# Expert bias of a mixture-of-experts layer moved from TensorE to VectorE, and two more PSUM slots for attention scores

**Trace summary.** One profiled execution on the slowest core, in us unless ns is written; L12 is line 12 of the kernel. 1 busy time (PEld: TensorE's weight loads), 2 busy tenths in 40 slices (PEclk: granted clock), 3 DMA queues, 4 the chain that ended last, 5 costly groups with the idle time before them and its releaser, 6 DMA issues.

```text
span 4049.0 us, 45673 instructions; the slowest of 8 cores (4045.0 to 4049.0 us)
## 1 busy us (share of the span) xinstructions
PE 3050.5 (75%) x15668; PEld 1347.9 (33%) x15668; DVE 963.2 (24%) x2098; ACT 855.8 (21%) x1354; POOL 28.6 (1%) x55
## 2 busy tenths in 40 slices
PE   2355454545545455838999999999999999999997
PEld 0122222222222222313434444443444434444443
DVE  5222222222222222361022222222212222222221
ACT  0232232223223223002211121211212211121210
POOL 0000000000000000000000000000000000000000
PEclk7555555555555555868999999999999999999998
DMA  2100000000000000040040222204022040222202
GB/s 85 32 1 1 1 1 1 1 1 1 1 1 1 1 1 1 7 78 1 1 84 1 42 42 37 48 1 78 6 42 42 6 79 1 47 37 42 42 1 83
DMA packets 7082, 98.76 MB, mean 24 GB/s; under 512 B 1860, under 2 KB 2260, under 8 KB 2260
## 3 DMA queue, kind: packets, MB, share of 16 engines
q0 software_dynamic: 3984, 77.79, 11.4%
q1 hardware_dynamic: 2884, 18.06, 1.3%
HBM read 165.10 MB, written 8.39 MB: 43 GB/s over the span
## 4 chain that ended last, share of the span: by engine, by line
PE 71%; DVE 12%; issue 7%; ACT 7%; DMA 1%; DVEq 1%; ACTq 0%; SPq 0%; POOL 0%
PE PM L822 25%; PE PM L734 25%; PE PS L429 6%; DVE SMASK L409 4%; ACT PT L414 4%; PE PS L390 4%; ACT PT L400 3%; PE PM L832 2%; DVE AVN L446 2%; PE PTR L453 2%; PE PS L335 2%; PE PS L496 2%; DVE RZ L441 1%; PE PS L351 1%; PE PS L360 1%
## 5 line engine op out<-in xcount | busy, mean ns | idle before, releaser
L822 PE MATMUL PM<-H1G,W 128*128 128x512 bf16 x4608 | 1044.2, 380 | 0.0
L734 PE MATMUL PM<-XLN,W 128*128 128x512 bf16 x4608 | 1017.8, 384 | 0.7 <-DVE WSB L692 0.7
L751 ACT ACTIVATE H1G<-PM,B1C 128x512 bf16<-128x512 f32 x576 | 395.9, 687 | 1714.6 <-PE PM L734 1714.6
L734 PEld LDWEIGHTS PM<-XLN,W 128*128 128x128 bf16 x4608 | 453.1, 99 | 560.0 <-issue 33.7
L822 PEld LDWEIGHTS PM<-H1G,W 128*128 128x128 bf16 x4608 | 429.4, 98 | 541.3 <-issue 59.1
L429 PE MATMUL PS<-VA,PT 128*128 128x65 bf16 x2560 | 176.5, 242 | 349.6 <-ACT PT L414 349.6
L839 DVE TENSOR_TENSOR XRES<-XRES,PM 128x512 f32<-128x512 f32 x288 | 198.1, 688 | 1014.5 <-PE PM L832 1014.5
L800 DVE TENSOR_TENSOR H1G<-H1G,WB 128x512 bf16<-128x512 bf16 x512 | 217.7, 425 | 700.0 <-ACT H1G L751 700.0
L390 PE MATMUL PS<-QT,KT 64*128 64x512 bf16 x640 | 322.3, 600 | 73.0 <-ACT PT L400 72.5
L400 ACT ACTIVATE PT<-PS 128x512 bf16<-128x512 f32 x384 | 208.9, 594 | 566.8 <-PE PS L390 566.3
L453 PE MATMUL PTR<-IDB,AVN 128*64 128x128 bf16 x256 | 69.6, 272 | 321.1 <-DVE AVN L446 321.1
(11 more groups left out here) (99 smaller groups left out, 848.7 us busy)
## 6 DMA issues: line engine op xcount, KB each, us to landing
W<-w1cat POOLq DMA_DIRECT2D x9, 4096.0 KB, 28.4
W<-w2cat POOLq DMA_DIRECT2D x9, 4096.0 KB, 29.1
XRES<-xt SPq DMA_DIRECT2D x8, 1024.0 KB
ot<-XRES SPq DMA_DIRECT2D x8, 1024.0 KB
WRF<-wr_rl POOLq DMA_DIRECT2D x1, 2048.0 KB, 17.0
MASKS<-c_masks SPq DMA_DIRECT2D x1, 1024.0 KB
B1C<-b1col POOLq DMA_DIRECT2D x9, 8.0 KB, 27.6
B2S<-b2row POOLq DMA_DIRECT2D x9, 2.0 KB, 3.1
```

The lines of the kernel that those rows point to most:

```text
L734: lambda e, psv=psv, kc=kc, ht=ht, tt=tt: e.matmul(psv, W1[:, kc * DFF + ht * 128: kc * DFF + (ht + 1) * 128], xln(kc)[:, tt * 512:(tt + 1 ...
L751: lambda e, h1sl=h1sl, psv=psv, e_i=e_i, ht=ht: e.activation(h1sl, psv, AF.Gelu, bias=B1C[:, (e_i % 2) * 16 + ht: (e_i % 2) * 16 + ht + 1]),
L822: lambda e, psv=psv, kc=kc, dtl=dtl, buf=buf: e.matmul(psv, W2[:, kc * D + dtl * 128: kc * D + (dtl + 1) * 128], H1G[:, buf * 8192 + kc * 512:
```

**Starting point.**

| what | before |
|---|---|
| time, median of 2 runs | 4051.92 us (4051.34 to 4052.5) |
| the profiled execution's own time | 4050.54 us |
| its span, slowest core | 4049.0 us (8 cores: 4045.0 to 4049.0) |
| PE busy | 3050.5 us, 75%, 15668 matmuls |
| DVE (VectorE) busy | 963.2 us, 24% |
| ACT (ScalarE) busy | 855.8 us, 21% |
| L832 (b2 matmuls, all 288) | 385 ns each |
| L839 (tile added to XRES), x288 | 198.1 us, 688 ns each |
| 2150 to 2400 us: PE busy, granted clock | 246.02 us of 250, 0.99 |
| 2150 to 2400 us: DVE busy, ACT busy | 53.36 us, 44.00 us |

**Computes.**

```python
x = x + attn(layernorm(x))          # softmax(q k^T / 8 * mask) v, then @ Wr + br
# mask multiplies the scores: masked keys stay in the softmax with exp(0)
flat = layernorm(x)
probs = softmax(flat @ router_w + router_b); weights = top-2 of probs, else 0
shared = gelu(flat @ sw1 + sb1) @ sw2 + sb2
h1 = gelu(einsum('td,edh->teh', flat, rw1) + rb1)
expert_out = einsum('teh,ehd->ted', h1, rw2) + rb2
x = x + shared + einsum('ted,te->td', expert_out, weights)
```

**Modification.**

1. In emit_mm2 the one-row matmul is gone. The bias is loaded as a column per partition (B2C, two buffers, f32) and VectorE adds it: after XRES += PSUM comes XRES = W x b2 + XRES over the same 128 x 512, with W the broadcast routing weights (ones for the shared expert).
2. vx_hist, which was read but never filled, is now filled: the first matmul of an mm2 tile also waits for the addition of the tile two before it.
3. The score blocks rotate through six slots, the fifth and sixth in PS2; V's projection waits for these two too. The wait for the second last exp stays.

```diff
-                slot_free = {r: ("ST", 0) for r in range(4)}
+                slot_free = {r: ("ST", 0) for r in range(6)}
...
-                        w = [ps2_free, ("SV", ln1_done)] if mt == 0 else []
+                        w = ([ps2_free, slot_free[4], slot_free[5],
+                              ("SV", ln1_done)] if mt == 0 else [])
...
-                            slot = rot % 4
+                            slot = rot % 6
                             rot += 1
-                            psv = PS4[:, slot * 512:(slot + 1) * 512]
+                            psv = (PS4[:, slot * 512:(slot + 1) * 512] if slot < 4
+                                   else PS2[:, (slot - 4) * 512:(slot - 3) * 512])
...
-                                       start=(kc == 0), stop=False),
-                                   waits=w)
-                        rhs = (WB[0:1, tt * 512:(tt + 1) * 512] if e_i > 0
-                               else ONES[0:1, 0:512])
-                        tr = P.emit("tensor",
-                               lambda e, psv=psv, dtl=dtl, e_i=e_i, rhs=rhs: e.matmul(
-                                   psv,
-                                   B2S[0:1, dtl * 128:(dtl + 1) * 128],
-                                   rhs, start=False, stop=True),
-                               waits=[("B2S_", gq_b2[e_i])], inc="ST")
+                                       start=(kc == 0), stop=(kc == 15)),
+                                   waits=w,
+                                   inc=("ST" if kc == 15 else None))
+                            if r is not None:
+                                tr = r
                         last_st = tr
+                        wsrc = (WB[:, tt * 512:(tt + 1) * 512] if e_i > 0
+                                else ONES[:, 0:512])
+                        b2ap = B2C[:, (e_i % 2) * 8 + dtl:(e_i % 2) * 8 + dtl + 1]
                         vx = P.emit("vector",
                                lambda e, psv=psv, dtl=dtl, tt=tt: e.tensor_add(
                                    xres(dtl)[:, tt * 512:(tt + 1) * 512],
                                    xres(dtl)[:, tt * 512:(tt + 1) * 512], psv),
                                waits=[("ST", tr)], inc="SV")
+                        vb2 = P.emit("vector",
+                               lambda e, wsrc=wsrc, b2ap=b2ap, dtl=dtl, tt=tt:
+                                   e.scalar_tensor_tensor(
+                                       xres(dtl)[:, tt * 512:(tt + 1) * 512],
+                                       wsrc, b2ap,
+                                       xres(dtl)[:, tt * 512:(tt + 1) * 512],
+                                       ALU.mult, ALU.add),
+                               waits=[("SV", vx), ("B2S_", gq_b2[e_i])], inc="SV")
                         pm2_free[slot] = ("SV", vx)
-                        state["xadd"] = vx
+                        vx_hist.append(vx)
+                        state["xadd"] = vb2
...
-                    b2_free = h1g_free[1]
+                    b2_free = ("SV", state["xadd"])
```

More of the change, by code:

```diff
@@ L83, in build_program @@
     b2row = dt("b2row", [NEXP, 1, D], F32, kind="ExternalInput").ap()
+    b2col_t = dt("b2col_t", [NEXP, 128, 8], F32, kind="ExternalInput").ap()
     c_ones = dt("c_ones", [128, 512], BF16, kind="ExternalInput").ap()
@@ L523, in build_program @@
                 WROW = FE(nc.sbuf_tensor("WROW", [1, T], BF16))
-                B2S = FE(nc.sbuf_tensor("B2S", [1, D], BF16))
+                B2C = FE(nc.sbuf_tensor("B2C", [128, 16], F32))
                 B1C = FE(nc.sbuf_tensor("B1C", [128, 32], F32))
@@ L540, in build_program @@
                 gq_b2 = [P.emit("gpsimd",
-                                lambda e: e.dma_start(out=B2S[0:1, 0:D], in_=b2row[0]),
+                                lambda e: e.dma_start(out=B2C[:, 0:8], in_=b2col_t[0]),
                                 inc="B2S_", inc_n=16)]
@@ L812, in emit_mm2 @@
                         psv = PM2[:, slot * 512:(slot + 1) * 512]
+                        tr = 0
                         for kc in range(16):
@@ L820, in emit_mm2 @@
                                     w.append(("W2S", gq_w2[e_i]))
-                            P.emit("tensor",
+                            r = P.emit("tensor",
                                    lambda e, psv=psv, kc=kc, dtl=dtl, buf=buf: e.matmul(
@@ L895, in build_program @@
                                 lambda e, e_i=e_i: e.dma_start(
-                                    out=B2S[0:1, 0:D],
-                                    in_=b2row[e_i]),
+                                    out=B2C[:, (e_i % 2) * 8:(e_i % 2) * 8 + 8],
+                                    in_=b2col_t[e_i]),
                                 waits=[b2_free], inc="B2S_", inc_n=16))
@@ L1069, in _host_layout @@
                       .reshape(NEXP, 1, D))
+    b2all = np.concatenate([sb2[None], rb2], axis=0)
+    com["b2col_t"] = cc(b2all.reshape(NEXP, 8, 128).transpose(0, 2, 1))
     bf = ml_dtypes.bfloat16
```

**After the run.** Run time went down by 2.3%.

Against the kernel before, run beside it, the changed kernel's time is 0.9769 of before, 95% interval 0.9667 to 0.987; on 4051.89 us (median of the kernel before in these runs) that is about 3958 us. A second and a third series gave 0.970 (0.9635 to 0.9766) and 0.9732 (0.9719 to 0.9745); in the third the median was 3943.47 us against 4052.72 us. The first interval is wide and reaches past 0.98, so that series alone doesn't show a gain of over 2%; the two later ones do. The plain median of the changed kernel's other 11 executions in the first series was as high as 4051.46 us, because in 11 of all 12 the longest core was 54 to 381 us over the usual 3939 us, at a lower mean granted clock; the comparison leaves the most disturbed executions out.

The account below looks back on a forecast made before the run. The expert part was taken as bound by TensorE, busy 246 of 250 us. The sum was 4052 - 121 + 6 = 3937 us, 8 times in 10 between 3918 and 3960 us; faster by over 2% with 0.92.

Parts of the forecast that it names:

- The price of one bias matmul: Expert part, TensorE's queue: each one-row matmul costs 0.42 us of cadence, so removing 288 saves 121 us.
- The rival: Expert part: only a plain matmul's pitch, 0.216 us, comes back; 62 us saved, 6 lost, 3996 us; within 2% had 0.07.
- VectorE's operation hidden within an expert: Within an expert: VectorE's two operations take 1.4 us in a tile of 3.46 us, so the added one is hidden.
- Its cost at the borders between two experts: Broadcast matmuls wait for one VectorE operation more, about 0.7 us x 8, and once at the end: 6 us.
- Six score slots: Attention: slots bring nothing; full score blocks wait for exp, masked ones for a chain of multiplication and exp.
- The newly filled wait: Expert part: the wait for the addition two tiles back is met some 2 us before it is asked.

**Why the prediction was right.**

The prediction was 3937 us, 8 times in 10 between 3918 and 3960 us: 121 us saved by taking 288 matmuls out of TensorE's queue, 6 us added by VectorE's new operation. In the third series, in which no core of the changed kernel was held up, it took 3943.47 us beside 4052.72 us. In the first series the ratio makes it 3958 us, just inside the range. The 6 us or so between 3937 and 3943 us lie in the added term, which was forecast at less than half its size; the width of the range covered it.

In what follows, the usual core of a kernel is the median span of its cores over all executions of a series, without those over 5 us above the middle.

**The main cause.** The kernel is faster because 288 one-row matmuls left TensorE's queue, in a part where TensorE is busy 246 of 250 us. Each took 0.42 us there, and nothing else of the change pays: with the matmul put back into the changed kernel, and all else kept, the usual core went from 3938.4 to 4061.8 us, 123 us, and in a later series from 3940.3 to 4062.4 us, 122 us; both are above the 4048 us of the kernel before. In the trace one PSUM tile of emit_mm2 went from 3.878 to 3.453 us, and 288 x 0.425 us is 122 us again.

**The price of one bias matmul, forecast at 0.42 us from the starts of its neighbours and not from its 0.385 us of duration: right.** The forecast sum was 121 us. The rival, that only the pitch of a plain matmul (0.216 us, 62 us in all) would come back and the time be 3996 us, is refuted by the 3.453 us of a tile, which is 16 x 0.216 and nothing for passing from tile to tile. The Trainium skill, TensorE: Matmul & The Clock Gate, section Back-to-back issue gap, gives N / 2.4 + 2.5 ns for the gap of warm matmuls, about 216 ns at 512 columns; the trace agrees (3.453 / 16 = 0.216 us). The same section calls that the isolated case and puts a sustained stream with weight loads at about 131 ns; here a sustained stream with a weight load for each matmul runs at 216 ns, and the measurement decides.

**VectorE's operation hidden within an expert: right.** In the changed kernel without this operation, tiles take the same 3.453 us.

**Its cost at the borders between two experts, forecast at 6 us: right in kind, half in size.** Leaving the operation out of the changed kernel saves 13 us (usual core 3938.4 against 3925.6 us), and the kernel that has both it and the matmul is 14 us above the kernel before. The forecast took 0.7 us for each of eight borders and the end. Two things were missed. The operation takes 0.75 us and starts 0.17 us after the addition, so a border's wait grew from 0.9 to 1.9 us, 7.4 us in all. And around TensorE's pause at the border the granted clock falls to its 1.2 GHz level for a while: for about 6.8 us at each of the eight borders before (mean clock of 20 us there 0.83), and with VectorE's operation for about 10.2 us at four of eight (mean 0.74), worth some 7 us more. Without VectorE's operation all eight were back at 6.8 us; with both it and the matmul three of eight had the longer one. With the end's 0.9 us (the same 0.75 + 0.17) that is 15 us, against the 13 to 14 measured.

**Six score slots, forecast at nothing: right.** Alone on the kernel before they gave 4051.88 us, ratio 0.998 (0.9937 to 1.0024), and the attention score matmuls waited 72.4 us for exp in place of 72.5 us. A slot isn't what they wait for.

**The newly filled wait, of a tile's first matmul for the addition two tiles back, forecast to be met before it is asked: borne out.** It was not run alone, but tiles of 16 matmuls follow without a gap with the wait in them.

**Cores held up at a granted clock of 0.81: not foreseen.** In the profiled execution of the first series two pairs of cores had stretches of about 160 us at this clock, each of which made its cores about 27 us longer, and the slowest core of eight sets the time. In 11 of the 12 executions of that series some core was long, which is why the first ratio (0.9769) lies above that of the usual cores (3939 / 4048 = 0.973). The two later series gave 0.970 and 0.973. The kernel before had long cores as well, in 10 of 23 and 2 of 11 executions; whether the change makes them more frequent stays open.

**What to carry to other kernels.**

Where TensorE is the bound, price a small matmul by how far apart its neighbours start: one with a single row and 512 columns took 0.42 us of the stream, twice a full one, and the same bias as an operation of the engine that was idle cost nothing inside the stream. Then look at the places where TensorE waits for that other engine: an added operation there costs its own time plus its gap (0.75 + 0.17 us here), and the clock around the pause has to be read too. And where several cores are bound to the slowest one, read a single core that was not disturbed before explaining the time.

**What the runs showed of the hardware that was not expected.**

- A one-row matmul of 512 columns in a stream of full ones costs 0.42 us of cadence, 0.2 us more than a full one. The load of its weights came 0.42 us after the load before it, with the load side idle in between, in the kernel before and again when the matmul was put back with weights of zero (122.0 us in 288 such gaps). What holds it back wasn't tried.
- The stretch at half clock (1.2 GHz) around a pause of TensorE had one of two lengths here. With a wait of 0.9 us for VectorE it was 6.8 us at all eight borders; with 1.9 us it was 6.8 us at four borders and 10.2 us at the other four.
- There is a granted clock of 0.81, between the 1.2 and 2.4 GHz levels. It came to both cores of a pair together, for about 160 us in one trace and 15 us in another, and not to the other cores, which did the same work. All three long stretches and all six short ones began within 20 us after the clock had come back to full at a border between experts. Core 0 of the changed kernel, at half clock, back at full, then at 0.81, and at full again (window, busy and count of PE, PEld, DVE, ACT and POOL, granted clock, DMA share, GB/s):

```profile
2995.00:2999.00 4.00, 3.36 (x8) 1.15 (x9) 1.18 (x2) 0.00 (x0) 0.00 (x0) 0.50 1.19 205
3001.00:3004.00 3.00, 3.00 (x15) 1.36 (x14) 0.85 (x2) 1.20 (x2) 0.00 (x0) 1.00 0.98 175
3010.00:3160.00 150.00, 148.94 (x561) 62.12 (x572) 38.44 (x71) 28.98 (x43) 0.00 (x0) 0.81 0.06 11
3168.00:3172.00 4.00, 3.95 (x19) 1.79 (x19) 1.13 (x3) 1.37 (x2) 0.00 (x0) 1.00 0.02 4
```

  The Trainium skill, TensorE: Matmul & The Clock Gate, part The HAM clock gate, tells of a peak-current limiter at 13/16 of the clock that takes a whole die once three of its cores run dense matmuls, and holds while the load lasts. The level agrees (0.81). The rest does not, by these traces: two cores of four were taken, the stretches ended while the matmuls went on, and with all eight cores dense, cores 2 and 7 without such a stretch read 0.98 or 0.99 in every 250 us from 1900 to 3900 us, as did the kernel before (0.99). But in other executions, of which no trace is kept, all four cores of one die were long together: 3 of 12 of the changed kernel in the first series (4289 to 4320 us in place of 3939 us) and 4 of 23 of the kernel before in the second (4319 to 4419 us in place of 4048 us). Whether those ran at 0.81 isn't known.
